# The first batch of the first attention layer: two raw weight buffers, another order on VectorE, and the last batch's queries and keys turned inside it

**Trace summary.** The page is one execution under the profiler, slowest core; times in us unless marked ns, Lnnn a source line. Parts: engine busy times, 40 slices in busy tenths (PEclk is TensorE's granted clock), DMA queues, the critical chain, the costliest instruction groups (busy, mean ns, idle before and its releaser), DMA issues.

```text
span 1150.9 us, 23686 instructions
## 1 busy us (share of the span) xinstructions
PE 1079.2 (94%) x8747; PEld 688.1 (60%) x8760; DVE 855.7 (74%) x1764; ACT 614.9 (53%) x1872; POOL 103.9 (9%) x67
## 2 busy tenths in 40 slices
PE   6778988996999999999999999999999999999998
PEld 4512233344567677776766867676866666666665
DVE  5866577787888888688888378888478888485446
ACT  4887887875555554255555255555245555433332
POOL 2100000000230101101010001000000102200001
PEclk8899999998999999999999999999999999999999
DMA  5120002010200000000000000000002000000001
GB/s 204 78 73 33 33 1 83 1 65 1 92 2 0 0 0 2 19 2 1 0 0 19 2 1 1 0 0 19 1 1 80 0 7 30 1 19 2 35 36 37
DMA packets 7841, 28.24 MB, mean 25 GB/s; under 512 B 1632, under 2 KB 2656, under 8 KB 6880
## 3 DMA queue, kind: packets, MB, share of 16 engines
q1 hardware_dynamic: 7776, 27.35, 6.5%
HBM read 21.05 MB, written 2.10 MB: 20 GB/s over the span
## 4 chain that ended last, share of the span: by engine, by line
PE 68%; DVE 18%; ACT 6%; issue 5%; DMA 1%; POOL 0%; DVEq 0%; POOLq 0%; ACTq 0%
PE ps L1489 11%; PE ps L1474 10%; PE ps L1755 7%; PE ps L1886 6%; PE ps L1706 5%; PE ps L1897 3%; PE ps L1689 3%; PE ps L1617 2%; DVE region_b_sb L1078 2%; ACT region_b_sb L599 2%; PE ps L1605 2%; PE ps L1664 2%; PE ps L1700 2%; PE ps L1384 2%; PE ps L1426 1%
## 5 line engine op out<-in xcount | busy, mean ns | idle before, releaser
L1489 PE MATMUL ps<-region_a_sb 128*128 (+1 forms) x768 | 186.0, 379 | 1.4 <-ACT region_b_sb L557 1.4
L482 ACT ACTIVATE region_b_sb<-ps 128x1024 f32<-128x1024 f32 x128 | 123.2, 1026 | 28.0 <-PE ps L1374 27.9
L1474 PE MATMUL ps<-region_a_sb 128*128 128x512 f16 x564 | 128.0, 379 | 4.4 <-issue 2.8
L563 ACT ACTIVATE region_b_sb<-ps 128x256 f32<-128x256 f32 x128 | 52.0, 406 | 127.2 <-PE ps L1489 127.2
L1489 PEld LDWEIGHTS ps<-region_a_sb 128*128 128x128 f16 x768 | 72.3, 98 | 71.0 <-issue 4.8
L1034 DVE RECIPROCAL region_b_sb<-region_b_sb 128x512 f32<-128x512 f32 x32 | 107.3, 3353 | 1.1
L398 POOL TENSOR_TENSOR region_b_sb<-region_b_sb,half_sb 128x8 f32<-128x8 f32 x32 | 52.4, 1637 | 549.2 <-DVE region_b_sb L1039 549.2
L1474 PEld LDWEIGHTS ps<-region_a_sb 128*128 (+1 forms) x564 | 54.6, 98 | 64.5 <-issue 4.0
L588 ACT ACTIVATE region_a_sb<-ps 128x128 f32<-128x128 f32 x256 | 66.9, 284 | 43.1 <-PE ps L1706 43.1
L599 ACT ACTIVATE region_b_sb<-ps,region_b_sb 128x64 f32<-128x64 f32 x256 | 77.8, 335 | 16.6 <-DVE region_b_sb L1116 14.5
L1755 PE MATMUL ps<-w_out_sb,region_b_sb 128*128 128x256 f16 x768 | 85.8, 273 | 0.0
(11 more groups left out here) (191 smaller groups left out, 2034.3 us busy)
## 6 DMA issues: line engine op xcount, KB each, us to landing
w_out_sb<-in_w_all SPq DMA_DIRECT2D x16, 448.0 KB, 4.0
xs_sb<-x_sb SPq DMA_DIRECT2D x8, 512.0 KB, 3.2
region_b_sb<-in_w_ff SPq DMA_DIRECT2D x3, 1024.0 KB, 4.8
region_b_sb<-in_x_t SPq DMA_DIRECT2D x4, 512.0 KB, 3.8
x_sb<-in_x SPq DMA_DIRECT2D x1, 2048.0 KB, 7.8
region_b_sb<-in_w_out SPq DMA_DIRECT2D x1, 2048.0 KB, 8.9
region_a_sb<-in_w_ug SPq DMA_DIRECT2D x1, 2048.0 KB, 8.1
out_x<-x_sb SPq DMA_DIRECT2D x3, 512.0 KB, 2.6
```

Of the source, the lines that this page charges most:

```text
L482: nc.scalar.activation(probs[:, s % 4], ps[:, 2 * (s % 2):2 * (s % 2) + 2, :], ACT.Exp).then_inc(exp_done, 1)
L1474: last = nc.tensor.matmul(ps[:, bank, :], columns_of(w, k, p, n * 128, 128), xp[:, k, :], start=(i == 0), stop=(i == len(products) - 1))
L1489: last = nc.tensor.matmul(ps[:, c % 2, :], xp[:, k, c * TOK:(c + 1) * TOK], columns_of(w, k, p, QKS, VG), start=(i == 0), stop=(i == len(p ...
```

**Starting point.**

| what | value |
|---|---|
| time, median of 3 runs | 1155.28 us (1154.6 to 1157.38) |
| the profiled execution | 1152.73 us, span 1150.9 us |
| PE (TensorE) busy over the span | 1079.2 us (94%) |
| DVE (VectorE) busy | 855.7 us (74%) |
| ACT (ScalarE) busy | 614.9 us (53%) |
| granted TensorE clock, mean | 0.983 of full |
| 57 to 75 us: busy PE, DVE, ACT; clock | 15.76, 12.94, 16.07 us of 18.00; 0.98 |
| 75 to 92 us: busy PE, DVE, ACT; clock | 11.55, 12.43, 12.09 us of 17.00; 0.90 |
| 50 to 106 us: L822 (first step of a rounding) waits for weights | 8.4 us in 2 waits |
| 50 to 106 us: L1392 (turn of the encoding) waits for the copy of L835 | 5.0 us in 2 waits |
| 50 to 106 us: L482 (exponentials) waits for scores | 9.1 us in 6 waits |

**Computes.**

```python
# layer 0, attention: 16 query heads, 4 key/value heads of 16 features
q, k = rms_norm(x @ Wq), rms_norm(x @ Wk); v = x @ Wv
q, k = rotary(q), rotary(k)
probs  = softmax(q / sqrt(16) @ k.T)            # per batch and head, 512 x 512
x = layernorm(x + (probs @ v) @ Wout)
# layer 0, feed-forward: x and weights rounded to float8 (E4M3), products in bfloat16
x = layernorm(x + ((gelu(x8 @ Wg8) * (x8 @ Wu8)) rounded) @ Wl8)
# layer 1: a gated recurrence in place of the softmax, and a Hadamard feed-forward
```

**Patch.** The diff is cut to its core; the new semaphores' declarations are left out.

- The second block of feed-forward weights gets a raw buffer of its own, in the second half of `w_out1`, and is loaded right away; the third block is loaded once the first is used. The second part of the next layer's weights, which goes to that half of `w_out1`, is loaded after the second block is used.
- The fourth batch's queries and keys are no longer turned between the first two score steps and the units, but inside units 0 and 1, in two PSUM banks (6 and 7) instead of four (4 to 7); VectorE copies the queries too, which ScalarE did before.
- VectorE's roundings, copies and divisions stand in another order, and ScalarE's conversion of the next layer's first weight part (`act_w1_high(0)`) moves from the third unit to the end of the fourth, VectorE's `w1_low(0)` behind the fourth unit's division.

```diff
+        w_raw_too = w_out1[:, 1].bitcast(f32)
...
-            for n in range(3):
-                if n:
-                    sp.wait_ge(w_raw_used, 2 * n)
-                sp.dma_start(w_raw, a["w_ff0"][n]).then_inc(ff0_loaded, 16)
-                if n == 0:
-                    load_part(0)
-                    load_part(1)
+            sp.dma_start(w_raw, a["w_ff0"][0]).then_inc(ff0_loaded, 16)
+            sp.dma_start(w_raw_too, a["w_ff0"][1]).then_inc(ff0_too_loaded, 16)
+            load_part(0)
+            sp.wait_ge(w_raw_used, 2)
+            sp.dma_start(w_raw, a["w_ff0"][2]).then_inc(ff0_loaded, 16)
+            sp.wait_ge(w_raw_used, 4)
+            load_part(1)
...
             act_exp(0, 0)
             act_exp(0, 1)
-            act_keep_queries(BATCH - 1)
...
-                    if (k, s) == (2, 3):
-                        act_w1_high(max(2 * b - 2, 0) if b != 1 else 1)
+                    if b and (k, s) == (2, 3):
+                        act_w1_high(2 * b - 2 if b > 1 else 1)
...
                 if k == KV - 1 and b == 0:
+                    act_w1_high(0)
                     act_enc_t(0)
...
-            keep_keys(BATCH - 1)
+
+            def keep_last_queries(half):
+                dve.wait_ge(last_q_turned, half + 1)
+                for c in (2 * half, 2 * half + 1):
+                    last = nc.vector.tensor_copy(q4t[:, BATCH - 1, :, c * TOK:(c + 1) * TOK],
+                                                 ps[:, 6 + c % 2, :].bitcast(f16).rearrange("p (h t) -> p h t", h=8))
+                last.then_inc(last_q_copied, 1)
+
+            def keep_last_keys():
+                dve.wait_ge(last_k_turned, 1)
+                for c in range(NCH):
+                    last = nc.vector.tensor_copy(kt0[:, BATCH - 1, :, c * TOK:(c + 1) * TOK],
+                                                 ps[:, 6 + c // 2, :].bitcast(f16)[:, c % 2 * KV * TOK:(c % 2 + 1) * KV * TOK]
+                                                 .rearrange("p (k t) -> p k t", k=KV))
+                last.then_inc(last_k_copied, 1)
...
-                dve.wait_ge(ff0_loaded, 16 * (n // 2) + 16)
+                raw = w_raw_too if n // 2 == 1 else w_raw
+                if n // 2 == 1:
+                    dve.wait_ge(ff0_too_loaded, 16)
+                else:
+                    dve.wait_ge(ff0_loaded, 16 * (n // 4) + 16)
...
             round_weights(0)
+            keep_last_queries(0)
+            take_enc(0)
+            keep_last_queries(1)
             round_weights(1)
-            take_enc(0)
+            keep_last_keys()
             round_weights(2)
             normalise_enc(0)
+            take_enc(1)
             round_weights(3)
-            take_enc(1)
+            normalise_enc(1)
             round_weights(4)
-            normalise_enc(1)
             take_enc(2)
             round_weights(5)
             normalise_enc(2)
-            w1_low(0)
             take_enc(3)
             normalise_enc(3)
+            w1_low(0)
...
             scores(0, 0)
             scores(0, 1)
-            turn_qk(BATCH - 1)
-            pe.wait_ge(q4t_copied, primed(BATCH * NCH))
-            pe.wait_ge(k4t_copied, primed(BATCH * NCH))
+
+            def turn_last_queries(half):
+                if half:
+                    pe.wait_ge(last_q_copied, half)
+                pe.wait_ge(q_pairs_done, (BATCH - 1) * NCH + 2 * half + 2)
+                q4p = q4[(BATCH - 1) % 2].rearrange("p c (h a) z d -> p c h (a z d)", a=2)
+                for c in (2 * half, 2 * half + 1):
+                    for h in range(8):
+                        last = nc.tensor.transpose(ps[:, 6 + c % 2, :].bitcast(f16)[:, h * TOK:(h + 1) * TOK],
+                                                   q4p[:, c, h, :], ident16[:, :])
+                last.then_inc(last_q_turned, 1)
+
+            def turn_last_keys():
+                pe.wait_ge(last_q_copied, 2)
+                pe.wait_ge(k_pairs_done, BATCH)
+                k4p = k4[(BATCH - 1) % 2].rearrange("p c k z d -> p c k (z d)")
+                for c in range(NCH):
+                    for k in range(KV):
+                        at_k = (c % 2 * KV + k) * TOK
+                        last = nc.tensor.transpose(ps[:, 6 + c // 2, :].bitcast(f16)[:, at_k:at_k + TOK],
+                                                   k4p[:, c, k, :], ident16[:, :])
+                last.then_inc(last_k_turned, 1)
+
+            pe.wait_ge(k4t_copied, primed((BATCH - 1) * NCH))
             for u in range(UNITS):
...
                     encoded(u, sc)
 
+                    if u == 0 and sc in (1, 3):
+                        turn_last_queries(sc // 2)
+                    if (u, sc) == (1, 1):
+                        turn_last_keys()
...
                     if b == 0:
                         pe.wait_ge(consts_loaded, 4 * 16)
+                        pe.wait_ge(last_k_copied, 1)
```

More of the change, by code:

```diff
@@ L192, in build_program @@
             xt0_even_loaded xt0_odd_loaded qkv_done ssq_done var_done rstd_done v_copied ropeparts_done rope_done
-            kn_done k_hi_done k_lo_done q_pairs_done k_pairs_done hi_done lo_done q4t_placed k4t_placed q4t_copied k4t_copied pads_done
+            kn_done k_hi_done k_lo_done q_pairs_done k_pairs_done hi_done lo_done q4t_placed k4t_placed q4t_copied k4t_copied last_q_turned last_q_copied last_k_turned last_k_copied pads_done
             scores_done exp_done probs_free enc_copied enc_turned rden_done enc_done
-            ff0_loaded w_magic_ready w_sum_ready w_raw_used enc0_turned enc0_t_ready out0_done
+            ff0_loaded ff0_too_loaded w_magic_ready w_sum_ready w_raw_used enc0_turned enc0_t_ready out0_done
             res_ready bn_ready moments_ready ln_var_ready ln_rstd_ready ln_ready
@@ L210, in build_program @@
          ropeparts_done, rope_done, kn_done, k_hi_done, k_lo_done, q_pairs_done, k_pairs_done, hi_done, lo_done, q4t_placed, k4t_placed, q4t_copied,
-         k4t_copied, pads_done, scores_done, exp_done, probs_free, enc_copied, enc_turned,
-         rden_done, enc_done, ff0_loaded, w_magic_ready, w_sum_ready, w_raw_used, enc0_turned,
+         k4t_copied, last_q_turned, last_q_copied, last_k_turned, last_k_copied, pads_done, scores_done, exp_done, probs_free, enc_copied, enc_turned,
+         rden_done, enc_done, ff0_loaded, ff0_too_loaded, w_magic_ready, w_sum_ready, w_raw_used, enc0_turned,
          enc0_t_ready, out0_done, res_ready, bn_ready, moments_ready, ln_var_ready, ln_rstd_ready, ln_ready,
@@ L818, in round_weights @@
                 w = slice((n % 2) * 1024, (n % 2 + 1) * 1024)
-                dve.wait_ge(ff0_loaded, 16 * (n // 2) + 16)
+                raw = w_raw_too if n // 2 == 1 else w_raw
[3 more added lines that the diff above has]
+                    dve.wait_ge(ff0_loaded, 16 * (n // 4) + 16)
                 if n:
                     dve.wait_ge(w_raw_used, n)
-                nc.vector.tensor_scalar(w_magic.bitcast(i32), w_raw[:, w].bitcast(i32), 0x7F800000, None,
+                nc.vector.tensor_scalar(w_magic.bitcast(i32), raw[:, w].bitcast(i32), 0x7F800000, None,
                                         ALU.bitwise_and).then_inc(w_magic_ready, 1)
@@ L826, in round_weights @@
                 dve.wait_ge(w_magic_ready, 2 * n + 2)
-                nc.vector.tensor_tensor(w_sum, w_raw[:, w], w_magic, ALU.add).then_inc(w_sum_ready, 1)
+                nc.vector.tensor_tensor(w_sum, raw[:, w], w_magic, ALU.add).then_inc(w_sum_ready, 1)
                 dve.wait_ge(w_sum_ready, n + 1)
```

**Estimate beforehand.** The first batch's exponentials and VectorE's work bound the stretch: first normalisation at about 76 us, 14 exponentials (13.2 us) and last matmuls end at about 91.8, 4.5 us earlier; hence 1151.0 us, 0.37% faster, range 1147 to 1155.

**Outcome.** New time over old: 0.9937, so faster.

The changed kernel takes 1147.54 us (median of 5 runs, 1145.68 to 1149.04) against 1155.01 us before (5 runs, 1153.33 to 1157.38): a ratio of 0.9937, 95% interval [0.9921, 0.9954], so 5 to 9 us less.

A forecast was written before the change was run, and what follows sets the result against it.

The forecast's parts named there:

- the earlier exponentials: First batch's start: exponentials go on at 54 us, where before they resumed only at 59.58 us.
- both kinds of wait go, the hole at the start and the loads: First batch: ScalarE's lost start and VectorE's two waits for weights, 8.4 us together, mostly go.
- half of the early gain: Up to the first normalisation, at about 76 us, much as before: half of what the earlier exponentials win is lost.
- The forecast's own sum: VectorE from 54.4 us: roundings 11.8, copies 4.2, take and normalisation 1.3, waiting some 4; first normalisation at about 76 us.
- VectorE's costs: First batch: 512 f16 columns copied in 0.35 us, query copies with keys some 4 us, a half-block rounding about 3.95 us.
- The wait for TensorE ahead of the first division: VectorE, from 54.4 us to the first normalisation: some 4 us of waiting for TensorE.
- 14 more exponentials from the first division to the end: From the first normalisation at about 76 us: 14 exponentials, 13.2 us, and the last matmuls end at about 91.8 us.
- VectorE's remaining roundings just fit: First batch, after the first normalisation: VectorE's remaining weight roundings just fit; no size given.
- the gain is kept: After the first batch's last encoding matmuls: what follows waits for their end, so a gain there should be kept.
- The way to a slower time, TensorE at the lower clock: Start: half clock, eight matmuls 1.94 against 1.07 us, turns stall ScalarE; batch 2 us later, 1157.5 us; slower 0.09.

**Why the prediction was right, and which of its steps was not.**

The forecast was 1151.0 us, faster by 0.37%, in a range of 1147 to 1155 us; the measured time is 1147.54 us against 1155.01 us, faster by 0.63%, near the range's lower end. The direction and the place were right; the size was too small, and one of the two sources that it named, the earlier exponentials, gave nothing that can be measured.

**The main cause.** The gain comes from the second raw buffer: VectorE no longer waits for feed-forward weights that can only be reloaded once the buffer is free. With the two buffers put alone into the kernel before, it took 1147.63 us against 1153.25 us, 0.9944 [0.9928, 0.9961] of before; with the loads alone undone in the changed kernel it was 1.0036 [1.0023, 1.0049], slower than before. The stretch from the first exponential to the first batch's last copy of the encoding, 44.06 us before and 37.98 us changed, was 38.99 us with the buffers alone and 46.88 us in the changed kernel with its loads undone. So this part alone gives 5.07 of the 6.08 us. A load took 4.8 us from issue to landing (median of three) and its reloads left VectorE idle for 4.2 us twice; the copies and divisions behind them came late, and TensorE's turns and encoding matmuls wait for those (2.97 us for one copy). The Trainium skill, DMA: Bandwidth & Descriptors, Rules for kernel authors, gives the general rule: issue a DMA early, compute meanwhile, and wait on its semaphore late. The trace agrees: the waits on this load, 8.4 us before, are gone after.

**Step: both kinds of wait go, the hole at the start and the loads.** Both went, but only the loads paid. The prediction said that half of the early gain, some 5 us of exponentials going on, is lost by the time of the first division. Nearly all of it is: with the fourth batch turned inside the units the first division ended 23.2 us after the first exponential (76.96 - 53.73), before 23.9 us, so 0.7 us are left. The forecast's own sum had it so, at 76 us "much as before"; its words on the half do not follow from that sum and are no part of its 4.5 us. Nor did the sum price the two sources apart. With the turning left ahead of the units, and the buffers and the new order kept, the stretch was 37.73 us twice, against 37.98 and 37.84 us with it inside, and the times were 0.9948 and 0.9938 of before against 0.9937 and 0.9948. The copies that ScalarE is spared are paid by VectorE, which then is what the third unit waits for: its first encoding matmuls start 0.15 us behind the division. With the turning ahead, the division was done 21.2 us after the first exponential, 1.9 us before those matmuls, and the exponentials set the pace. The two kernels come out level for different reasons.

**Step: VectorE's costs.** Right. A copy of 128x1024 in f16 took 0.69 us (0.35 us for 512 columns was the estimate's source), a rounding 3.92 us (72.41 to 76.33; forecast 3.95). The wait for TensorE ahead of the first division came to 4.5 us where the forecast had some 4, and the whole sum up to that division to 23.2 us after the first exponential where the forecast meant 23.6. The copies of queries go at twice the columns per microsecond of the f32 copies of 512 columns, which took 0.68 us. That fits the Trainium skill, VectorE: DVE Perf Modes, Why PSUM operands drop a tier: an operand in PSUM allows at most two elements in a cycle, and f32 only one.

**Step: 14 more exponentials from the first division to the end.** This is the term that was mis-sized. Since `probs`, the buffer of exponentials, holds four steps, four exponentials of the third unit are already done when its matmuls wait; 12 remain, 1.9 us less at 0.94 us each. They ran from 78.54 to 90.20 us in the changed kernel. From the division to the end of the last matmuls, the forecast had 15.8 us (76 to 91.8: 13.2 us of exponentials and 2.6 us that it does not itemise), and 14.7 us were measured (76.96 to 91.64). The stretch came to 37.98 us where the forecast's 91.8 us meant 39.4 us.

**Step: VectorE's remaining roundings just fit.** Right with the new order, which the prediction did not weigh. With the old order in the changed kernel the stretch was 43.15 us and the time 0.9974 [0.9963, 0.9984] of before, about half of the gain: the second copy stood behind a rounding, and TensorE waited 2.97 us for it. Without the turning the order is worth little, 1.26 us of stretch (38.99 to 37.73) and nothing that the times resolve; there the old order's break in the exponentials was ScalarE's weight conversion (1.72 us), which the new order moves to the end.

**Step: the gain is kept.** Right in the first pair of traces. From the last copy to the residual (x plus the projected attention) both kernels took 8.30 us, and the rest 1046.12 and 1045.69 us. In the changed kernel's second trace the first of these took 9.99 us, by a longer output projection, which also came and went in the kernel that turns ahead, without a change of code.

**The way to a slower time, TensorE at the lower clock.** The forecast feared sparse work at the start, the lower clock, and turns that stall ScalarE. All three came, but stayed small: eight encoding matmuls took 1.93 us (granted clock 0.50) in the first round of the changed kernel, at 56.25 us, and 1.06 to 1.17 us from 59 us on; each of the three turns left ScalarE waiting for 0.91 to 0.97 us.

What stays open: the times' difference, 7.5 us in the first comparison and 6.2 us in the second, and the stretch's 6.1 us agree within the intervals, so whether anything beyond the stretch was won cannot be said. With the old order in the changed kernel the stretch kept 0.91 us and the time 2.93 us; that gap is not explained.

**What to carry to other kernels.**

When a buffer is reloaded in the middle of a busy stretch, look for another that is idle just then (here half of a tensor that is needed later) and load it ahead: that part alone gave nearly the whole gain. Before moving work from a full engine into a loop, ask which engine the loop's next hand-over waits for; here copies taken off ScalarE landed on VectorE, and closing a 5 us hole on ScalarE won nothing that could be measured. Where parts of a change lean on one another, as the turning does on the new order, time each with and without the others.

**What was not expected of the hardware.**

The same kernel ran its output projection of 16 matmuls in 3.72 us in one execution and in 5.41 us in another (5.36 and 3.72 us in the kernel that turns ahead), with the same instructions before it. In the changed kernel, the granted clock was 0.83 over the 9.99 us around the long one and 1.00 over the 8.30 us around the short one. The same two levels of the mean stand side by side here:

```profile
89.38:99.32 9.94, 7.19 (x30) 5.55 (x32) 3.31 (x5) 2.91 (x4) 0.00 (x0) 0.83 0.30 95
```

```profile
91.71:100.01 8.30, 5.55 (x30) 4.34 (x32) 3.31 (x5) 2.92 (x4) 0.00 (x0) 1.00 0.35 111
```

The first line is from the kernel that turns ahead, the second from the changed one; the columns are the stretch, its length, busy us and count of PE, PEld, DVE, ACT and POOL, the clock, the DMA share and GB/s. In both, TensorE had worked with short gaps until just before: it turned a few blocks and waited for VectorE's division and ScalarE's copy. A difference of 1.6 us between two single traces at such a place says nothing about a change.
